# The last rows of a graph layer placed one by one between expert tiles, with VectorE making their products

## The chip, the core and the metric

The kernel runs on one core of a Trainium2 chip. The metric is the device time of one execution in microseconds (us), median over several runs. Five engines work side by side and wait for each other on semaphores: TensorE (PE; its weight loads are PEld), VectorE (DVE), ScalarE (ACT), GpSimd (POOL) and SyncE (SP), which only issues transfers. ACT and POOL issue transfers too; POOL's are the indirect ones, which gather or scatter rows by a list of row numbers.

## What is computed

One layer over 6250 nodes of 256 features: graph attention and linear attention are added to the nodes, then a mixture of experts is added. The last part of the reference, which the last stage finishes:

```python
x = x + gnn(xn, edges) + mix(xn)
xn = layernorm(layernorm(x)) * gamma + beta
logits = xn @ Wr + br                      # 8 experts
top_vals, top_idx = top_k(logits, 2)
w_full = softmax(top_vals) spread by top_idx
for e in range(8):
    h = gelu(xn @ W1[e] + b1[e], approximate=False)
    y = y + (h @ W2[e] + b2[e]) * w_full[..., e, None]
out = x + y
```

In the graph part each node's sum over its edges is divided by the sum of their weights; the node's own edge (row times its weight `w_self`) is added first.

## The kernel before, in words

Rows of nodes are worked on in rounds of up to 7 tiles of 128 rows (`SIZES`). A round adds a node's own part to its edge sums, divides, adds the base row, normalises, picks two experts, counts and sends each row to the experts' input lists in DRAM (`expert_in`). Seven rounds are done while the edges still run. The eighth, the **last round**, has 3 tiles and needs all edges; it stands in `tail_stage`, the last stage, which has the rest of the program between the end of the edges (2206 us) and the end.

The last stage works on `REST` = 28 expert tiles of 256 rows (28 others, the carried ones, were worked on earlier, their results are in `y_rows`). For tile n:

- SP loads its 256 rows (`rows_in(n)`, L2270) into one of 3 slots and the expert's weights, 1 MB (`weights(n)`, L2277 and L2278), into one of 3 slots; the slot comes free when `down(n - 3)` ends.
- PE turns the rows (`rows_across`, L2380), multiplies by W1 (`up`, L2392), by W2 (`down`, L2404). Its order is up(n), rows_across(n + 1), down(n - 1).
- ACT applies GELU (L2359).
- DVE scales the turned rows (`rows_back(n + 1)`, L2432 to L2436), and makes the result (`result(n - 1)`, L2448, L2450).
- POOL adds the result to the output in DRAM with two indirect scatters (`result(n)`, L2327). Before the first it waits for DVE's result and until both scatters of tile n - 1 have landed.

Beside that POOL gathers, for 35 tiles of 128 nodes, the two carried expert rows of each node (`early_rows(t)`, two gathers, L2317): one into its place, the other into one of `GS` slots; DVE adds them (`early_sum(t)`, L2453), and that frees the slot. POOL does `AHEAD` = 5 such pairs before `result(0)`, then those of `TILES_AFTER[n]` after `result(n)`: one pair, two after tiles 2, 5, 8 and 11, none after the last two. DVE adds the first five behind `result(2)`, and those of `TILES_AFTER[n]` behind `result(n + 3)` (`LAG`).

The last round's steps are numbers u of `part.scalar`, `part.vector` and `part.tensor`; `STEPS` says behind which tile each engine does which. ACT multiplies the 12 pieces of rows by `w_self` (4, L386) and, once DVE has added and inverted (5), by the inverse (6, L395); DVE adds the base row (7, L489) and takes moments (8, 9); 10 to 20 normalise, turn and make logits; 29 to 33 pick, count and give places; then POOL sends the 3 tiles behind `result(5)`, ACT clears the lists' ends (`pads`), and DVE makes the list of the last 17 tiles (`tile_list`); the tiles from `KNOWN` = 11 on need all of that. The edge sums of the last round come by 16 small transfers (`part.sums`, L285), 8 by SP (heads 0 and 1) and 8 by ACT; its rows by L291 and L292. SP stores the new rows (L299) after step 7, behind the loads of tile 3 and ahead of those of tile 4.

Of the kernel before, what the change touches and what calls it, by code (L numbers as in the profile page):

```python
# [14 lines left out]
ALU = mybir.AluOpType  # L15
# [188 lines left out]
class Round:  # L204


    def __init__(self, i, k=0, t=0, l=0, s=0, m=0, turned=False, spread=False):
        self.first, self.gt = sum(SIZES[:i]), SIZES[i]
        self.k, self.t, self.l, self.s, self.m, self.turned, self.spread = k, t, l, s, m, turned, spread
# [22 lines left out]
def rows_part(g, sems, ps):  # L232
# [239 lines left out]
    def vector(dve, own, r, u):  # L472
# [7 lines left out]
        if u == 5:  # L480
            dve.wait_ge(dev_ready, 3 * r.k + 1)
# [5 lines left out]
        elif u == 7:  # L487
            dve.wait_ge(dev_ready, 3 * r.k + 2)
# [9 lines left out]
        elif u == 11:  # L498
            dve.wait_ge(dev_ready, 3 * r.k + 3)
# [93 lines left out]
def tile_list(dve, own, g, count, tiles, partial):  # L593
# [5 lines left out]
    own.do(dve.tensor_tensor(room[:, :], taken[0:1, :], cap[0:1, :], ALU.subtract))  # L599
    own.do(dve.tensor_scalar(room_i[:, :], room[:, :], float(MT - 1 if partial else 0), None, ALU.add))  # L600
    own.do(dve.tensor_scalar(room_i[:, :], room_i[:, :], MT.bit_length() - 1, None, ALU.arith_shift_right))
    own.do(dve.tensor_copy(room[:, :], room_i[:, :]))
    own.do(dve.tensor_tensor(room[:, :], room[:, :], done[:, :], ALU.subtract))
    own.do(dve.tensor_tensor_scan(upto[:, :], unit[:, :], room[:, :], 0.0, ALU.mult, ALU.add))

    own.do(dve.tensor_scalar(coef[:, :], room[:, :], float(-MT), float(CAP), ALU.mult, ALU.add))
    own.do(dve.scalar_tensor_tensor(out=coef[:, 0:E - 1], in0=done[:, 1:E], scalar=float(MT), in1=coef[:, 0:E - 1],
                                    op0=ALU.mult, op1=ALU.add))
    own.do(dve.scalar_tensor_tensor(out=coef[:, :], in0=done[:, :], scalar=float(-MT), in1=coef[:, :], op0=ALU.mult, op1=ALU.add))
# [12 lines left out]
    own.do(dve.tensor_tensor(done[:, 1:E], done[:, 1:E], upto[:, 0:E - 1], ALU.subtract))  # L622

# [1541 lines left out]
def tail_stage(nc, g):  # L2165
# [11 lines left out]
    GS = 5  # L2177
    AHEAD = 5
    LAG = 4
    GATHERS_IN = [2] * GATHERED_TILES  # L2180
    TILES_AFTER, at_tile = {}, AHEAD
    for n in range(REST - 2):
        work = 0
        most = 4 if n in (2, 5, 8, 11) else 2
        while at_tile < GATHERED_TILES and work + GATHERS_IN[at_tile] <= most:
            work += GATHERS_IN[at_tile]
            TILES_AFTER.setdefault(n, []).append(at_tile)
            at_tile += 1
    assert at_tile == GATHERED_TILES
    last = Round(EARLY)  # L2190
    STEPS = {1: (4, 5, 6, 7, 8, 9), 2: (10, 11, 12), 3: (13, 14), 4: (15, 16, 17, 18, 19, 20), 5: (29, 30), 6: (31, 32, 33)}
    SENDS_AT = 5
    PADS_AT = max(STEPS) + 1
# [10 lines left out]
    with ExitStack() as ctx:  # L2204
# [28 lines left out]
        second = after_rows(GS * DIM).rearrange("p (s d) -> p s d", s=GS)  # L2233
# [14 lines left out]
        y_in += [Since(old["mix_loads"], 16 * old["MIX_LOADS"]), Since(sem("y_in"), 0)]  # L2248
# [14 lines left out]
        def _(sp):  # L2263
# [42 lines left out]
        def _(pool):  # L2306
# [5 lines left out]
            def early_rows(t):  # L2312
# [3 lines left out]
                for c in range(2 - GATHERS_IN[t], 2):  # L2316
                    pool.indirect_dma_start(  # L2317
                        out=second[:, t % GS, :] if c else early[:, t, :], out_offset=None, in_=y_rows[:, :],
                        in_offset=bass.IndirectOffsetOnAxis(ap=y_at[:, c, t:t + 1], axis=0)).then_inc(y_in[t % GS].sem, 16)

# [9 lines left out]
            for t in range(AHEAD):  # L2330
# [12 lines left out]
        def _(act):  # L2343
            part.sums(act, last, range(G_HEADS // 2, G_HEADS))
# [8 lines left out]
            for n in range(T):  # L2353
# [8 lines left out]
                for u in STEPS.get(n, ()):  # L2362
# [9 lines left out]
        def _(pe):  # L2372
# [35 lines left out]
            for n in range(T):  # L2408
                up(n)
                if n + 1 < T:  # L2410
# [105 lines left out]
```

## Time and profile before

| what | value |
|---|---|
| median of 3 runs | 2507.95 us (2502.75 to 2509.33) |
| the profiled execution's own time | 2508.31 us |
| its span in the profile | 2506.6 us |
| busy: PE / DVE / ACT / POOL | 1681.1 / 1336.9 / 824.1 / 1777.2 us |
| bytes moved by DMA | 483.96 MB, mean 193 GB/s |

The span is the time from the first to the last instruction of the trace; 1.7 us of the profiled time lie outside. The busy shares are means over stages with different limits. The edge stage, which takes most of the span, is untouched; what follows is read from 2214 us on, where the last stage begins.

### The profile page before, as it was taken

How to read it: one execution, taken by the hardware profiler on the slowest of the kernel's cores; microseconds unless marked ns; L12 is line 12 of the kernel's file. 1: busy time of each engine (PE TensorE's matmuls, PEld its weight loads, DVE VectorE, ACT ScalarE, POOL GpSimd, SP SyncE). 2: the span in 40 equal slices, each digit the busy share in tenths (PEclk: the TensorE clock that was granted, in tenths of full speed). 3: DMA queues.
4: the chain of work that ended last, by engine and by line, in shares of the span. 5: the costliest groups of instructions: out<-in, count | busy, mean ns of one | idle time of the engine just before them, and what ended most of it. 6: DMA issues, size and time to landing. Idle time of an engine off the chain costs nothing. (4 is left out here: it accounts for less than half of the span.)

```text
span 2506.6 us, 56941 instructions
## 1 busy us (share of the span) xinstructions
PE 1681.1 (67%) x18165; PEld 1346.5 (54%) x18165; DVE 1336.9 (53%) x4612; ACT 824.1 (33%) x2485; POOL 1777.2 (71%) x1803
## 2 busy tenths in 40 slices
PE   5677765666767546566566677776777776758992
PEld 4544444545555435445445456555666565647882
DVE  5644455556666444554644655655666645535443
ACT  3433331223333133143143254245343453422220
POOL 1577777777777777777777776677777777746773
PEclk9787775665666555555555577787797786779996
DMA  9577776645565554576576587588678866667886
GB/s 295 145 197 200 201 193 184 192 116 147 147 182 147 149 134 123 150 202 183 159 197 199 168 255 222 164 253 266 179 233 274 249 176 182 186 189 207 241 242 193
DMA packets 317808, 483.96 MB, mean 193 GB/s; under 512 B 77671, under 2 KB 241593, under 8 KB 312893
## 3 DMA queue, kind: packets, MB, share of 16 engines
q0 software_dynamic: 90960, 240.58, 36.0%
q1 hardware_dynamic: 217420, 231.15, 30.1%
q10 hardware_dynamic: 9120, 8.49, 1.0%
q8 instruction: 149, 2.44, 0.4%
q14 instruction: 159, 1.29, 0.2%
HBM read 403.01 MB, written 110.57 MB: 205 GB/s over the span
## 5 line engine op out<-in xcount | busy, mean ns | idle before, releaser
L1262 POOL DMA_INDIRECT region<-node_table,src_idx x1612 | 1571.8, 975 | 535.8 <-issue 462.9
L1456 PE MATMUL ps_p<-region 128*32 128x65 f32 x12896 | 385.5, 286 | 378.3 <-DVE region L1702 377.6
L1456 PEld LDWEIGHTS ps_p<-region 128*32 128x32 f32 x12896 | 298.0, 149 | 471.4 <-DVE region L1702 452.8
L1325 ACT ACTIVATE region<-ps_s,region 128x128 f32<-128x128 f32 x806 | 251.1, 363 | 474.8 <-PE ps_s L1436 471.0
L1702 DVE TENSOR_TENSOR region<-region,ps_p 128x512 f32<-128x512 f32 x403 | 277.0, 687 | 175.4 <-ACT ps_p L1330 98.6
L1441 PEld LDWEIGHTS ps_s<-region 128*128 128x128 f32 x1612 | 336.7, 274 | 60.1 <-issue 27.3
L1330 ACT ACTIVATE ps_p<-region 128x16 f32<-128x16 f32 x403 | 75.6, 188 | 877.8 <-DVE region L1696 872.6
L1436 PE MATMUL ps_s<-ident,region 128*128 128x128 f32 x403 | 163.0, 404 | 264.5 <-DVE region L1696 260.3
L1441 PE MATMUL ps_s<-region 128*128 128x32 f32 x1612 | 317.8, 331 | 3.2 <-ACT region L1325 2.4
L1695 DVE TENSOR_TENSOR region<-region,ps_s 128x32 f32<-128x32 f32 x403 | 74.7, 185 | 393.7 <-DMA region<-node_table,src_idx 338.8
L1436 PEld LDWEIGHTS ps_s<-ident,region 128*128 128x128 f32 x403 | 94.1, 234 | 288.1 <-DVE region L1696 282.9
L1710 DVE SCALAR_TENSOR_TENSOR acc<-ps_p,region,acc 128x65 f32 x806 | 192.9, 281 | 80.6 <-issue 58.0
L1688 DVE TENSOR_TENSOR region<-bm,drep 128x64 f32<-128x64 f32 x403 | 92.3, 229 | 164.3 <-issue 164.3
L2392 PE MATMUL ps_eu<-region 128*128 128x256 f32 x448 | 112.9, 410 | 22.6 <-DVE region L2436 16.6
L2327 POOL DMA_INDIRECT out_dram<-acc,rows_of x56 | 91.1, 1626 | 39.5 <-issue 37.6
L1685 DVE TENSOR_TENSOR region<-region 128x128 f32<-128x128 f32 x403 | 115.0, 285 | 0.5 <-DVE region L1678 0.3
L2392 PEld LDWEIGHTS ps_eu<-region 128*128 128x128 f32 x448 | 92.0, 208 | 39.4 <-DVE region L2436 18.1
L1472 PE MATMUL ps_x<-region 128*128 128x384 f32 x196 | 102.8, 660 | 0.0
L2317 POOL DMA_INDIRECT acc<-y_rows,acc x70 | 70.8, 1011 | 43.1 <-DVE acc L2453 22.1
L2404 PE MATMUL ps_ey<-region 128*128 128x256 f32 x448 | 101.3, 379 | 0.0
L2359 ACT ACTIVATE region<-ps_eu,b1s 128x256 f32<-128x256 f32 x112 | 46.6, 470 | 146.4 <-PE ps_eu L2392 146.3
L2404 PEld LDWEIGHTS ps_ey<-region 128*128 128x128 f32 x448 | 83.2, 190 | 10.3
(370 smaller groups left out, 2397.4 us busy)
## 6 DMA issues: line engine op xcount, KB each, us to landing
region<-in_W_dram SPq DMA_DIRECT2D x84, 512.0 KB, 5.5
expert_in<-run_rows SPq DMA_DIRECT2D x280, 130.0 KB
region<-node_table,src_idx POOLq DMA_INDIRECT x1612
acc<-in_W_dram SPq DMA_DIRECT2D x28, 512.0 KB
region<-expert_in SPq DMA_DIRECT2D x47, 260.0 KB, 5.1
acc<-base_rows SPq DMA_DIRECT2D x13, 896.0 KB, 7.1
qkv_rows<-region SPq DMA_DIRECT2D x49, 194.0 KB
y_rows<-acc SPq DMA_DIRECT2D x28, 256.0 KB
```

Source lines behind the costliest of these rows:

```text
L1262: pool.indirect_dma_start(out=rows[:, s, j, :], out_offset=None, in_=table[:, :], in_offset=bass.IndirectOffsetOnAxis(ap=src_idx[:, n * SU ...
L1325: m = act.activation(maskT[:, s % 2, k, :], ps_s[s % 2][:, 0:P], ACT.Copy, scale=here[:, k, at(n)])
L1436: pe.transpose(ps_s[s % 2][:, 0:P], mask[:, n % ML].rearrange("p j w -> p (j w)"), ident[:, :]).then_inc(maskT_ps, 1)
L1441: m = pe.matmul(ps_s[s % 2][:, 2 * P:2 * P + SUB * 8], maskT[:, s % 2, k, :], dsel[:, n % ML, k].rearrange("p j c -> p (j c)"), start=k == ...
L1456: m = pe.matmul(ps_p[s % 2][h * WIN:(h + 1) * WIN, 0:HC], wts[:, s % 2, j, h, :], rows[:, s, j, h * HC:(h + 1) * HC], start=j == 0, stop=j ...
L1472: m = pe.matmul(ps_x[2 + a % 2][:, 0:3 * HID], xT_tiles[:, a % XT, c, :], w_q[:, c, :], start=c == 0, stop=c == KC - 1)
L1685: own.step(dve.tensor_tensor(mask[:, n % ML], bcast(rel[:, bass.ds(n * SUB, SUB)], 2, WIN), bcast(win, 1, SUB), ALU.is_equal))
L1688: own.do(dve.tensor_tensor(dsel[:, n % ML], bcast(bm, 1, 2), bcast(drep[:, bass.ds(c, 2), :], 2, SUB), ALU.mult))
L1702: dve.tensor_tensor(wts[:, s % 2], bcast(mask[:, n % ML], 2, G_HEADS), bcast(ex_ps(s), 3, WIN), ALU.mult).then_inc(w_ready, 1)
L1710: m = dve.scalar_tensor_tensor(out=a, in0=ps_p[s % 2][:, 0:HC], scalar=here[:, k, at(n)], in1=a, op0=ALU.mult, op1=ALU.add)
L2392: m = pe.matmul(ps_u[2 * (n % 2) + f // 2][:, (f % 2) * MT:(f % 2 + 1) * MT], w1s[n % WS][:, c, f * P:(f + 1) * P], xeT[:, n % 2, c, :], s ...
L2404: m = pe.matmul(ps_y[n % 2][:, b * DIM:(b + 1) * DIM], hidT[:, n % 2, c, b * P:(b + 1) * P], w2s[n % WS][:, c, :], start=c == 0, stop=c == ...
```

## The change

Only `tail_stage`, the steps of a round that is `alone`, and `tile_list` (cut in two halves that run the same instructions) are changed.

- **Steps:** each engine has a table of its own, and PE and DVE have two places per tile: PE behind `up` (`PE_UP`) or behind `down` (`PE_DOWN`), DVE behind `rows_back` (`DVE_ROWS`) or behind `result` (`DVE_RESULT`).
- **Products:** steps 4 and 6 are gone from ACT; step 5 on DVE starts with one product by `w_self`, step 7 with one by the inverse. Step 11 then waits for the first count of `dev_ready`.
- **Slots:** 7 in place of 5 for gathered rows, 7 pairs ahead of `result(0)`; behind `result(n)` one pair for n up to 23, two for 9, 12, 15 and 18. DVE adds one pair behind each tile from tile 1 on (three each from tile 24).
- **Opening:** SP issues the weights of tile 2 behind the last round's rows and sums, and issues 4 of the sums instead of 8; ACT issues 12.

```diff
-            dve.wait_ge(dev_ready, 3 * r.k + 1)
+            if r.alone:
+                dve.wait_ge(row_in, rows_in_by(r))
+                weight = w_self[:, r.first * G_HEADS:(r.first + n) * G_HEADS].rearrange("p (t h) -> p t h", h=G_HEADS)
+                own.do(dve.tensor_tensor(num, num, bcast(weight, 3, HC), ALU.mult))
+            else:
+                dve.wait_ge(dev_ready, 3 * r.k + 1)
...
         elif u == 7:
-            dve.wait_ge(dev_ready, 3 * r.k + 2)
+            if r.alone:
+                own.do(dve.tensor_tensor(num[:, :, :, 0:F_HEAD], num[:, :, :, 0:F_HEAD], bcast(rl, 3, F_HEAD), ALU.mult))
+            else:
+                dve.wait_ge(dev_ready, 3 * r.k + 2)
...
-    GS = 5
-    AHEAD = 5
-    LAG = 4
+    GS = 7
     GATHERS_IN = [2] * GATHERED_TILES
-    TILES_AFTER, at_tile = {}, AHEAD
-    for n in range(REST - 2):
...
+    TILES_AFTER, at_tile = {}, GS
+    for n in range(REST - 4):
+        for _ in range(2 if n in (9, 12, 15, 18) else 1):
...
-    STEPS = {1: (4, 5, 6, 7, 8, 9), 2: (10, 11, 12), 3: (13, 14), 4: (15, 16, 17, 18, 19, 20), 5: (29, 30), 6: (31, 32, 33)}
+    PE_UP = {4: (15,), 5: (19,), 6: (31,)}
+    PE_DOWN = {3: (13,), 4: (17,)}
+    ACT_STEPS = {3: (10, 12, 13, 14), 4: (18,), 6: (31,)}
+    DVE_ROWS = {2: (7, 8), 3: (11,), 4: (16,), 5: (20, 29), 6: (32,)}
+    DVE_RESULT = {1: (5,), 2: (9,), 5: (30,), 6: (33,)}
...
             weights(1)
-            loads(2)
+            rows_in(2)
             part.sync(sp, last, 0)
-            part.sums(sp, last, range(0, G_HEADS // 2))
+            part.sums(sp, last, (0,))
+            weights(2)
...
-            for t in range(AHEAD):
+            for t in range(GS):
                 early_rows(t)
...
-            part.sums(act, last, range(G_HEADS // 2, G_HEADS))
+            part.sums(act, last, range(1, G_HEADS))
...
                 if n + 1 < T:
                     rows_back(n + 1)
+                for u in DVE_ROWS.get(n, ()):
+                    part.vector(dve, own, last, u)
+                if n == PADS_AT:
+                    tile_list(dve, own, g, LAST_LIST, list_at(g, len(LISTS)), True, (0,))
                 if n:
                     result(n - 1)
-                for u in STEPS.get(n, ()):
+                for u in DVE_RESULT.get(n, ()):
                     part.vector(dve, own, last, u)
...
-                if n == LAG - 1:
-                    for t in range(AHEAD):
-                        early_sum(t)
-                for t in TILES_AFTER.get(n - LAG, ()):
+                due = len(TILES_AFTER.get(n - 1, ())) if n < T - 4 else 3
+                for t in range(summed, min(summed + due, GATHERED_TILES)):
                     early_sum(t)
```

How the order moves, as the built programs have it. DVE behind the result of tile 0 (L2448 and L2450 before, L2470 and L2472 now), before:

```order
L2450 TENSOR_TENSOR acc<-region,gates 128x512 [waits dve_steps]
L484 TENSOR_TENSOR acc<-acc 128x780 [waits last_dev_ready]
L485 RECIPROCAL acc<-acc 128x12 [waits dve_steps]
L489 TENSOR_TENSOR acc<-acc 128x768 [waits dve_steps,last_dev_ready]
L493 BN_STATS acc<-acc 128x6 [waits dve_steps]
...
L2427 TENSOR_LOAD tile_expert [waits dve_steps]
L2427 ISA x2
L2432 ISA [waits xe_ps]
L2432 COPY b1s<-b1T 128x5
```

and now (L2475 is the first `early_sum`, L494 and L497 are step 7):

```order
L2472 TENSOR_TENSOR acc<-region,gates 128x512 [waits dve_steps]
L484 TENSOR_TENSOR acc<-acc,w_self 128x780 [waits last_row_in]
L489 TENSOR_TENSOR acc<-acc 128x780 [waits dve_steps]
L490 RECIPROCAL acc<-acc 128x12 [waits dve_steps]
L2475 TENSOR_TENSOR acc<-acc 128x256 [waits dve_steps,gathered1]
...
L2454 ISA [waits xe_ps]
L2454 COPY b1s<-b1T 128x5
...
L494 TENSOR_TENSOR acc<-acc 128x12x64
L497 TENSOR_TENSOR acc<-acc 128x768 [waits dve_steps]
```

`rows_back(3)` (L2432, now L2454) stood behind steps 5, 7, 8 and 9 and their two waits for ACT; now it stands behind step 5 and one `early_sum` alone. SP's opening, before:

```order
L2270 DMA xe<-expert_in 128x2x260
...
L2277 DMA region<-in_W_dram 128x2x512
L2278 DMA region<-in_W_dram 128x4x256
L291 DMA acc<-node_table 128x3x260
L292 DMA acc<-base_rows 128x3x256
L285 DMA acc<-acc 32x3x65 x8
L2266 TENSOR_LOAD tile_start [waits last_sent]
```

and now:

```order
L2289 DMA xe<-expert_in 128x2x260
L291 DMA acc<-node_table 128x3x260
L292 DMA acc<-base_rows 128x3x256
L285 DMA acc<-acc 32x3x65 x4
...
L2296 DMA region<-in_W_dram 128x2x512
L2297 DMA region<-in_W_dram 128x4x256
L2285 TENSOR_LOAD tile_start [waits last_sent]
```

The weights of tile 2 have moved behind the six transfers of the last round that SP still issues; the store L299 keeps its place behind the loads of tile 3.

## Rows read from the trace of the kernel before

**Rows 1.** Chain that ended last: start us, us, what.

```profile
2474.34 1.56 POOL out_dram L2327
...
2476.20 2.73 DMA out_dram<-acc,rows_of
...
```

**Rows 2.** Timeline of POOL, 2236 to 2268 us: start, length, instruction, [idle before].

```profile
2237.36 1.64 POOL L2327 DMA_INDIRECT out_dram<-acc,rows_of  x1 [0.31 <-issue]
...
2262.91 1.28 POOL L2317 DMA_INDIRECT acc<-y_rows,acc  x1 [22.06 <-DVE acc L2453]
2264.50 0.98 POOL L2317 DMA_INDIRECT acc<-y_rows,acc  x1 [0.31 <-issue]
2265.79 1.62 POOL L2327 DMA_INDIRECT out_dram<-acc,rows_of  x1 [0.30 <-issue]
...
```

**Rows 3.** Waits of POOL, 2214 to 2480 us: total us, times, longest.

```profile
POOL out_dram L2327 <- issue: 37.6, 54, 3.6
...
POOL out_dram L2327 <- DVE acc L2450: 1.9, 2, 1.6
```

**Rows 4.** Timeline of POOL: first scatters of results 5, 6, 8, 9, 12, 26.

```profile
2299.53 1.61 POOL L2327 DMA_INDIRECT out_dram<-acc,rows_of  x1 [0.62 <-issue]
...
2317.44 1.64 POOL L2327 DMA_INDIRECT out_dram<-acc,rows_of  x1 [0.30 <-issue]
...
2333.62 1.62 POOL L2327 DMA_INDIRECT out_dram<-acc,rows_of  x1 [2.10 <-issue]
...
2342.80 1.83 POOL L2327 DMA_INDIRECT out_dram<-acc,rows_of  x1 [0.43 <-issue]
...
2367.91 1.62 POOL L2327 DMA_INDIRECT out_dram<-acc,rows_of  x1 [0.30 <-issue]
...
2468.82 1.62 POOL L2327 DMA_INDIRECT out_dram<-acc,rows_of  x1 [0.30 <-issue]
...
```

**Rows 5.** Timeline of DVE: steps 5 and 7, `rows_back(3)`, first early sums, result 5.

```profile
2241.29 0.97 DVE L484 TENSOR_TENSOR acc<-acc 128x780 f32<-128x780 f32 x1 [7.93 <-ACT acc L386]
...
2245.62 0.96 DVE L489 TENSOR_TENSOR acc<-acc 128x768 f32<-128x768 f32 x1 [3.10 <-ACT acc L395]
...
2250.40 0.17 DVE L2432 COPY b1s<-b1T 128x5 f32 x1 [1.41 <-issue]
...
2262.22 1.76 DVE L2453 TENSOR_TENSOR acc<-acc 128x256 f32<-128x256 f32 x5
...
2291.83 0.69 DVE L2450 TENSOR_TENSOR acc<-region,gates 128x512 f32<-128x512 f32 x1
```

**Rows 6.** Timelines of ACT and SP: transfers issued in the opening.

```profile
2213.69 6.78 ACTq L285 DMA_DIRECT2D acc<-acc  x8
...
2222.32 10.41 SPq L285 DMA_DIRECT2D acc<-acc  x8
...
2248.76 0.41 SPq L2270 DMA_DIRECT2D region<-expert_in  x1
```

**Rows 7.** Timeline of PE: up of tiles 2, 3, 11 and 27.

```profile
2233.12 3.69 PE L2392 MATMUL ps_eu<-region 128*128 128x256 f32 x16 [1.33 <-issue]
...
2251.67 5.17 PE L2392 MATMUL ps_eu<-region 128*128 128x256 f32 x16 [8.74 <-DVE region L2436]
...
2334.07 3.62 PE L2392 MATMUL ps_eu<-region 128*128 128x256 f32 x16
...
2452.36 3.62 PE L2392 MATMUL ps_eu<-region 128*128 128x256 f32 x16
```

**Rows 8.** Landing of transfers by line: first POOL's L2327, then SP's L2270.

```profile
DMA to landing us min/median/max: 2.7/4.8/8.3
...
DMA to landing us min/median/max: 3.0/5.2/7.2
```

**Rows 9.** Stretches: us, busy by engine (instructions), PEclk, DMA share, GB/s.

```profile
2214.00:2238.00 24.00, 18.11 (x76) 14.54 (x74) 6.09 (x24) 4.52 (x9) 18.34 (x21) 0.86 0.95 304
2238.00:2334.00 96.00, 75.53 (x330) 64.30 (x331) 43.68 (x160) 30.23 (x75) 52.90 (x43) 0.88 0.76 207
```

More of the change, by code:

```diff
@@ L590, in wait, with tile_list @@
         eng.wait_ge(self.sem, self.base + n)
-def tile_list(dve, own, g, count, tiles, partial):
+def tile_list(dve, own, g, count, tiles, partial, parts=(0, 1)):
     taken, cap, done, ramp, unit = (g[k] for k in ("taken", "cap", "done", "ramp", "unit"))
@@ L598, in tile_list @@
     E = EXPERTS
[L599 to L609, printed above, removed]
+    if 0 in parts:
+        rooms_left(dve, own, g, partial)
+    if 1 not in parts:
+        return
     l3 = le[:, 0:count * E].rearrange("p (t e) -> p t e", e=E)
@@ L2176, in tail_stage @@
     MS = YS + 3
[L2177 to L2179 removed]
+    GS = 7
     GATHERS_IN = [2] * GATHERED_TILES
[L2181 to L2191 removed]
+    TILES_AFTER, at_tile = {}, GS
+    for n in range(REST - 4):
+        for _ in range(2 if n in (9, 12, 15, 18) else 1):
+            if at_tile < GATHERED_TILES:
+                TILES_AFTER.setdefault(n, []).append(at_tile)
+                at_tile += 1
+    assert at_tile == GATHERED_TILES
+    last = Round(EARLY, alone=True)
+    PE_UP = {4: (15,), 5: (19,), 6: (31,)}
[3 more added lines that the diff above has]
+    DVE_RESULT = {1: (5,), 2: (9,), 5: (30,), 6: (33,)}
     SENDS_AT = 5
[L2193 removed]
+    PADS_AT = 7
     assert SENDS_AT < KNOWN - 3 and PADS_AT < KNOWN - 3
@@ L2232, in after_rows @@
             return v if dt == F32 else v.bitcast(dt)
-        second = after_rows(GS * DIM).rearrange("p (s d) -> p s d", s=GS)
+        second = [after_rows(DIM) for _ in range(5)] + [carve(DIM) for _ in range(GS - 5)]
         y_at = g["place_buffers"]["y_at"]
@@ L2247, in tail_stage @@
         y_in = [Since(old["gathered"][i], 64 * len(range(i, BLOCKS, old["SL"]))) for i in (1, 2, 3)]
-        y_in += [Since(old["mix_loads"], 16 * old["MIX_LOADS"]), Since(sem("y_in"), 0)]
+        y_in += [Since(old["mix_loads"], 16 * old["MIX_LOADS"])] + [Since(sem(f"y_in{i}"), 0) for i in range(GS - 4)]
         early_done, sum_done = Since(old["gdiag"], 1), Since(old["smax_ready"], 1)
@@ L2317, in early_rows @@
                     pool.indirect_dma_start(
-                        out=second[:, t % GS, :] if c else early[:, t, :], out_offset=None, in_=y_rows[:, :],
+                        out=second[t % GS] if c else early[:, t, :], out_offset=None, in_=y_rows[:, :],
                         in_offset=bass.IndirectOffsetOnAxis(ap=y_at[:, c, t:t + 1], axis=0)).then_inc(y_in[t % GS].sem, 16)
@@ L2361, in _ @@
                 m.then_inc(hid_ready, 1)
-                for u in STEPS.get(n, ()):
+                for u in ACT_STEPS.get(n, ()):
                     part.scalar(act, last, u)
@@ L2409, in _ @@
                 up(n)
+                for u in PE_UP.get(n, ()):
+                    part.tensor(pe, last, u)
                 if n + 1 < T:
@@ L2413, in _ @@
                     down(n - 1)
-                for u in STEPS.get(n, ()):
+                for u in PE_DOWN.get(n, ()):
                     part.tensor(pe, last, u)
@@ L2452, in early_sum @@
                 y_in[t % GS].wait(dve, 16 * sum(GATHERS_IN[t % GS:t + 1:GS]))
-                dve.tensor_tensor(early[:, t, :], early[:, t, :], second[:, t % GS, :], ALU.add).then_inc(early_done.sem, 1)
+                dve.tensor_tensor(early[:, t, :], early[:, t, :], second[t % GS], ALU.add).then_inc(early_done.sem, 1)
             rows_back(0)
+            summed = 0
             for n in range(T):
```

32 lines of the change are left out of this document (23 added, 9 removed).

## The prediction

> **What bounds the kernel now.** I read the chain that ended last first. It leads back over the last tile's scatters to POOL, and over POOL's previous result [rows 1]: the end is set by when POOL hands in its 28th result, not by PE. So the second view is POOL's timeline. POOL hands in result 0 at 2237.36 us, starts its second scatter 1.9 us later, and then stands still for 22.06 us, until DVE's first early sum frees a slot; result 1 starts at 2265.79 [rows 2]. From there on it never starves. The wait table [rows 3] has 37.6 us of idle time ahead of scatters put down to "issue"; 0.3 of each is POOL's own gap between two instructions, 16 us over 54, and the other 21 us stand ahead of first scatters. The kernel says what that is: `result(n)` waits for the landing of `result(n - 1)`, whose scatters take 4.8 us in the median [rows 8]. DVE's results are not it: result 5 was ready at 2292.52, and POOL took it up at 2299.53 [rows 4, 5]. The 1.9 us put down to DVE [rows 3] are small either way.
>
> So two things make the last stage's time: when POOL gets past the 22 us stop, and what one result costs from then on. The second I price by what POOL does between two results:
>
> - one pair of gathers: 7.21 us late in the stage (2367.91 to 2468.82, 14 results) and 8.09 us early, where other transfers land (2317.44 to 2333.62, two results) [rows 4];
> - two pairs: 9.18 us (2333.62 to 2342.80) [rows 4];
> - two pairs and the six sends of the last round: 17.91 us (2299.53 to 2317.44) [rows 4], so the sends cost 17.91 - 9.18 = 8.73;
> - no pair: 5.52 us (2468.82 to 2474.34) [rows 1, 4].
>
> By these prices the kernel before, from result 1, is 7 x 8.09 + 17.91 + 3 x 9.18 + 14 x 7.21 + 5.52 = 208.5 us; the rows say 2474.34 - 2265.79 = 208.55 [rows 1, 2]. The late and early means were read from this very stretch, so this shows only that nothing is missing from the sum.
>
> Why the stop is 22 us long is told by DVE's and PE's timelines. The first early sum stands behind `result(2)`, at 2262.22 [rows 5], and DVE could not get there: step 5 waited 7.93 us for ACT's products, step 7 another 3.10 us, and `rows_back(3)` came only at 2250.40 [rows 5]; PE had stood 8.74 us before `up(3)` [rows 7].
>
> **The change part by part.** *The first early sum.* It moves from behind `result(2)` to behind step 5 at tile 1. Step 5 now needs only the sums' landing. In the trace before DVE gets ACT's 12 products at 2241.29 [rows 5]; step 6, which is 12 as well, let DVE wait 3.10, so some 3 us for either, and the sums landed near 2238. They were issued by ACT in 6.78 us for 8 and by SP in 10.41 us for 8, which ended at 2232.7 [rows 6]. Now SP issues 4, some 5 us less, ahead of the weights, and ACT 12, some 3.4 us more, so they should land earlier, about 2231; I keep 2238 as the late bound. Then product and sum take 0.97 each by the same shape [rows 5], the inverse 0.2 (an estimate), one early sum 0.35 (five take 1.76 [rows 5]): at 2234 to 2241 the slot is free. POOL comes for it later still: 14 gathers ahead of `result(0)` in place of 10 are 4 x (0.98 + 0.30) = 5.1 us more [rows 2], so result 0 starts at 2242.5, ends 3.85 us on, and tile 7's gather finds its slot free from 2246.3. The stop of 22.06 us goes.
>
> *Result 1.* It needs the landing of result 0 (second scatter issued at 2244.4, plus 4.8: 2249.2 [rows 8]), POOL's own pair (2248.9), and DVE's result of tile 1. For the last, the weights of tile 2 are what is late next: SP issues them behind the last round's rows and sums now, in a stretch whose DMA share is 0.95 already [rows 9]. Before, `up(2)` started at 2233.12, with 1.33 us of idle time that no engine ended, which is those weights [rows 7]. I add 4 us, with 0 and 11 as ends: 0 if the order inside the queue does not matter, 11 if the weights queue for all of SP's 10.41 us. From 2237: `up` 3.7 [rows 7], turning at most 0.9 (four instructions of the size of `up`'s sixteen or less), `rows_back` 1.3 to the end of its scaling (2250.40 to 2251.67 [rows 5, 7]) and 0.4 more (an estimate), step 7 two times 0.96, step 8 some 1.2 (half of what steps 8 and 9 took from 2246.58 to 2250.40 less 1.41 of idle time), result two times 0.69 [rows 5]: 2248. So result 1 starts at 2249.5 (2249 to 2255), against 2265.79: 16.3 us earlier.
>
> *From result 1 to result 27.* Two pairs more lie ahead of it, so 27 pairs remain in place of 29, and in other places: eight results with one pair up to result 9, at 8.09 (64.7) and the sends (8.7); four with two pairs, 9.18 (36.7); eleven with one, 7.21 (79.3); three with none, 5.52 (16.6). Together 206.0, against 208.55. Result 27 starts at 2455.5 in place of 2474.34: 18.8 us earlier. The ends of this term: the early eight at 7.21 give 7 us more; the three without a pair at 7.21, since PE still loads weights beside two of them, take 5 us.
>
> *PE must keep ahead.* The store of the new rows stands ahead of tile 4's rows on SP. Step 7 ended at 2246.58 and those rows were issued at 2248.76, 2.2 us on [rows 5, 6], and take 5.2 to land [rows 8]. With step 7 at 2245.4, tile 4's rows are there at 2252.8, and `up(4)` starts at some 2257. Seven tiles at PE's pace of 7.39 (2334.07 to 2452.36, 16 tiles [rows 7]) and some 4 to 8 us for the moved steps and for late weights bring `up(11)` to 2313 to 2317, where it was 2334.07; 16 more bring `up(27)` to 2431 to 2435, before 2452.36. `up`, two `down` of the same sixteen instructions and the result are three times 3.62 and 1.4 [rows 5, 7], so PE and DVE end at 2443 to 2447, 8 us ahead of POOL. Tiles 2 to 5 are closer: there POOL may wait 1 or 2 us for DVE. I take 1.
>
> *The products on DVE.* Two instructions of 0.96 or 0.97 [rows 5] replace ACT's, whose 24 instructions leave 6 us of ACT free that nobody waits for. On DVE they lie in tiles 1 and 2, where it waits for PE anyway. While five early sums ran on DVE, a gather of POOL beside them took 1.28 us, and the next 0.98 [rows 2, 5]: 0.3 us for each product that meets a POOL instruction, 0.6 in all. The Trainium skill's page "SBUF — State Buffer", section "Who interferes with whom", says that a VectorE instruction with two inputs in SBUF blocks a GpSimd instruction that reads SBUF. By that rule the products cost POOL up to their length, 1.9 us, and the time would be 1.3 us longer than with the row's price; the trace shows a part of it only.
>
> *At nothing:* the tables for PE and ACT (the same instructions at places between tiles, covered by the 8 us that PE leads), the halves of `tile_list` (same instructions, 4 us of DVE at tile 7, in the lead as well), ACT's four more issues (3.4 us, GELU of tile 0 then ends near 2227.5, `down(0)` starts near 2228).
>
> **Sum:** 18.8 - 1 - 0.6 = 17 us. From the profiled execution's 2508.3 that is 2491; the median before is 2507.95, 0.4 below it. I predict 2490.5.
>
> **Rivals.**
>
> *Transfers are the bound (2500).* What SP loads earlier makes other loads later. For it: the opening's DMA share of 0.95, and 0.76 up to 2334 [rows 9], which would rise when the stretch gets shorter. If weights are 11 us late, result 1 starts at 2255, and if five of the later results with one pair cost 8.09 as well: 17 - 5.5 - 4.4 = 7, so 2501. The Trainium skill's page "DMA: Bandwidth & Descriptors", section "Issuing engines are not separate DMA queues", says that transfers of all engines share the same 16 DMA engines, so that issuing from another engine saves only issue time. By it the sums that ACT takes over land no sooner, which fits this rival; no run here shows it yet.
>
> *POOL gets short waits (2481).* If landings are quick, a result with one pair costs what POOL itself needs, 6.6 to 6.7 (two scatters of 1.6, two gathers of 1, gaps of 0.3). Nineteen results then save 0.55 to 1.4 each, and PE's 2447 becomes the bound, with 4 us of POOL behind: 26 to 28 us, 2481.
>
> *Landings fall into the weight loads (2517).* The other side. Each result frees a weight slot at the same moment, so SP issues 1 MB when DVE's result is ready. Before, POOL came 7 us late to each result, past that load; now it is close behind. The scatter's longest landing is 8.3, 3.5 over the median [rows 8]. If each of the 26 results cost 1.7 us more (half of that), 44 - 17 = 27 us slower would be the most, and a third of it, 9 us slower, is likelier, since POOL falling back takes it out of the load again: 2517. It decides from 0.65 us a result on; the early price of 8.09 against 7.21 shows that 0.9 is possible.
>
> *The stop stays (2508).* If the sums land past 2246 on a full queue, the first early sum is late and POOL stops as before, only elsewhere. Against it: 8 us between 2238 and 2246.
>
> **How the numbers follow.** Forecast 0.52, transfers 0.20, short waits 0.15, landings 0.07, the stop stays 0.06. About 0.3% (7.5 us) is what a measurement of this kernel can tell from no change. Faster: forecast, short waits and most of the transfers case, 0.82; the rest of that case and the stop that stays, 0.11; slower 0.07. The range goes from below the short waits, 2477, to past the transfers case, 2503; the landings case, the stop and tails lie outside.
>
> **What would show it.** Right: POOL's wait for the early sum of 22 us is gone, result 1 starts at 2247 to 2255, `rows_back(3)` near 2242, `up(11)` at 2313 to 2317, POOL never waits long for DVE past tile 6, and from result 1 to result 27 some 206 us pass. Wrong: result 1 past 2258, a one-pair result above 8 us past tile 11, or the last wait of the stage being PE's.

## The result, and the profile after

| | kernel before | changed kernel |
|---|---|---|
| median | 2506.01 us (19 runs, 2496.89 to 2511.61) | 2495.91 us (19 runs, 2488.17 to 2502.84) |
| profiled execution: its time / span | 2508.31 / 2506.6 us | 2491.62 / 2489.9 us |

The ratio is 0.9959, with an interval of [0.9948, 0.9971]: 10.1 us, 0.41%, faster. The predicted 2490.5 us is 5.4 below the median and 1.1 below the profiled execution.

The profiled execution makes the forecast look better than it was. The edge stage, whose code is the same, ended 3.6 us earlier in it: the first `rows_across` of the last stage starts at 2213.72 us before and at 2210.16 now (2208.5 to 2218.7 over all profiles of this study). So from here on a **stage clock** is used: microseconds since that instruction. Result 27's first scatter starts at 2474.34 - 2213.72 = 260.6 before, and 2457.55 - 2210.16 = 247.4 now. The last stage gained 13.2 us, not 17.

The chain that ended last still leads over the last tile's scatters to POOL, as in [rows 1]:

```profile
2457.55 1.55 POOL out_dram L2347
...
2459.40 2.72 DMA out_dram<-acc,rows_of
```

Timeline of POOL, changed kernel, in place of [rows 2] (start, length, instruction, idle before):

```profile
2239.60 1.65 POOL L2347 DMA_INDIRECT out_dram<-acc,rows_of  x1 [0.30 <-issue]
2241.55 1.57 POOL L2347 DMA_INDIRECT out_dram<-acc,rows_of  x1 [0.30 <-issue]
2243.43 1.02 POOL L2337 DMA_INDIRECT acc<-y_rows,acc  x1 [0.30 <-issue]
2244.75 0.98 POOL L2337 DMA_INDIRECT acc<-y_rows,acc  x1 [0.30 <-issue]
2249.83 1.62 POOL L2347 DMA_INDIRECT out_dram<-acc,rows_of  x1 [4.10 <-issue]
...
2257.93 1.62 POOL L2347 DMA_INDIRECT out_dram<-acc,rows_of  x1 [2.00 <-DVE acc L2472]
...
2266.57 1.62 POOL L2347 DMA_INDIRECT out_dram<-acc,rows_of  x1 [2.53 <-DVE acc L2472]
...
2274.87 1.62 POOL L2347 DMA_INDIRECT out_dram<-acc,rows_of  x1 [2.19 <-DVE acc L2472]
...
2282.86 1.62 POOL L2347 DMA_INDIRECT out_dram<-acc,rows_of  x1 [1.89 <-DVE acc L2472]
...
2308.53 1.80 POOL L2347 DMA_INDIRECT out_dram<-acc,rows_of  x1 [4.26 <-issue]
...
2326.84 1.62 POOL L2347 DMA_INDIRECT out_dram<-acc,rows_of  x1 [3.94 <-issue]
```

The stop of 22.06 us is gone: behind result 0 (2239.60) POOL gathers at once. Result 1 starts at 2249.83. The 4.10 us of idle time ahead of it are the landing of result 0. Then comes what the prediction had put at 1 us: results 2, 3, 4 and 5 each wait for DVE, 8.6 us in the four rows from 2257.93 to 2282.86. The last two rows are results 7 and 9, which wait for the landing of the result before: DVE had them ready 9 and 7 us earlier.

Timeline of DVE, in place of [rows 5]:

```profile
2231.46 0.97 DVE L484 TENSOR_TENSOR acc<-acc,w_self 128x780 f32<-128x780 f32 x1
...
2233.85 0.43 DVE L2475 TENSOR_TENSOR acc<-acc 128x256 f32<-128x256 f32 x1
2238.28 0.17 DVE L2454 COPY b1s<-b1T 128x5 f32 x1 [4.01 <-PE ps_ex L2400]
...
2243.55 0.69 DVE L2472 TENSOR_TENSOR acc<-region,gates 128x512 f32<-128x512 f32 x1
```

Step 5 no longer waits, the first early sum comes at 2233.85 in place of 2262.22, `rows_back(3)` at 2238.28 in place of 2250.40, and result 1 is ready at 2244.2, 5.6 us before POOL takes it.

Timeline of PE, in place of [rows 7]: the turning of tile 4's rows, then up of tiles 4, 8, 9, 10, 11 and 27 (the last number but one is the count of instructions):

```profile
2249.65 1.12 PE L2400 MATMUL ps_ex<-ident,region 128*128 128x128 f32 x4 [4.61 <-DMA region<-expert_in]
...
2255.70 3.62 PE L2412 MATMUL ps_eu<-region 128*128 128x256 f32 x16
...
2287.41 3.62 PE L2412 MATMUL ps_eu<-region 128*128 128x256 f32 x16
...
2297.89 5.16 PE L2412 MATMUL ps_eu<-region 128*128 128x256 f32 x16 [2.97 <-issue]
...
2309.46 3.69 PE L2412 MATMUL ps_eu<-region 128*128 128x256 f32 x16 [2.52 <-issue]
...
2319.00 3.69 PE L2412 MATMUL ps_eu<-region 128*128 128x256 f32 x16 [0.89 <-issue]
...
2438.20 3.62 PE L2412 MATMUL ps_eu<-region 128*128 128x256 f32 x16
```

PE's longest wait is now for tile 4's rows, which SP issues behind the store of the new rows; and from up(8) to up(11) it takes 31.6 us where three tiles at its pace of 7.39 take 22.2. SP's timeline shows what is short there, the weights of tiles 9 and 10, and then the rows of tile 11:

```profile
2287.76 0.38 SPq L2296 DMA_DIRECT2D region<-in_W_dram  x1
...
2295.09 0.37 SPq L2296 DMA_DIRECT2D region<-in_W_dram  x1
2295.57 1.42 SPq L2297 DMA_DIRECT2D region<-in_W_dram  x1
2310.42 0.37 SPq L2289 DMA_DIRECT2D xe<-expert_in  x1
```

The weights of tiles 9 and 10 are issued 10 and 14 us before up(9) and up(10) start, while POOL's six sends land; no engine ended those two waits, and the turned rows were ready before, so they were for weights. Then SP stands until 2310 for the sends and the lists. Stretches, in place of [rows 9], with the same columns:

```profile
2214.00:2238.00 24.00, 19.46 (x76) 15.84 (x76) 6.89 (x20) 5.63 (x12) 18.51 (x19) 0.83 1.01 343
2238.00:2334.00 96.00, 84.00 (x402) 72.09 (x401) 47.47 (x175) 26.76 (x57) 60.94 (x49) 0.96 0.87 231
...
2285.00:2322.00 37.00, 29.79 (x134) 24.80 (x134) 16.65 (x60) 5.86 (x14) 25.28 (x21) 0.95 0.93 253
```

The opening runs at a DMA share of 1.01 (0.95 before) and the 96 us behind it at 0.87 (0.76), with PE 84.0 us busy in place of 75.5 and a granted clock of 0.96 in place of 0.88 (nearly all of it at the upper level, 2.4 GHz), with PE standing less.

### The profile page after: what moved, and what is told of

Read it like the earlier page. It is cut to its first block and busy times, and to the rows that moved or that the text cites. A ratio compares the mean times of both kernels' runs of the same rounds, so it can differ in the third digit from the quotient of the medians.

```text
span 2489.9 us, 56919 instructions
## 1 busy us (share of the span) xinstructions
PE 1681.0 (68%) x18165; PEld 1343.6 (54%) x18165; DVE 1337.9 (54%) x4614; ACT 818.6 (33%) x2461; POOL 1774.9 (71%) x1803
## 5 line engine op out<-in xcount | busy, mean ns | idle before, releaser
L1349 ACT ACTIVATE ps_p<-region 128x16 f32<-128x16 f32 x403 | 75.5, 187 | 883.3 <-DVE region L1715 879.2
L2412 PEld LDWEIGHTS ps_eu<-region 128*128 128x128 f32 x448 | 88.3, 200 | 29.8 <-issue 13.2
L458 PE MATMUL ps_x<-acc 128*128 128x260 f32 x140 | 73.5, 621 | 8.7 <-ACT region L424 5.1
```

Source lines behind the costliest of these rows:

```text
L2412: m = pe.matmul(ps_u[2 * (n % 2) + f // 2][:, (f % 2) * MT:(f % 2 + 1) * MT], w1s[n % WS][:, c, f * P:(f + 1) * P], xeT[:, n % 2, c, :], s ...
```

## The experiments

Each compares with the kernel before on the same chip. The table gives stage clocks of one profiled execution each: DVE's first early sum, result 1 on POOL, up(4) and up(11) on PE, the end of DVE's last result, the start of result 27 on POOL.

| kernel | early sum | result 1 | up(4) | up(11) | DVE's last | result 27 |
|---|---|---|---|---|---|---|
| before | 48.5 | 52.1 | 47.3 | 120.4 | 250.7 | 260.6 |
| changed | 23.7 | 39.7 | 45.5 | 108.8 | 240.1 | 247.4 |
| slots and pairs alone | 35.5 | 41.4 | 48.0 | 115.2 | 248.4 | 255.7 |
| steps alone | 43.6 | 46.9 | 42.5 | 105.7 | 244.2 | 258.6 |
| products on ACT | 22.7 | 39.6 | 45.3 | 106.2 | 237.7 | 245.3 |
| opening undone | 26.0 | 38.7 | 44.4 | 105.8 | 238.8 | 250.3 |
| one gather | 23.1 | 36.6 | 46.6 | 108.8 | 238.8 | 245.6 |
| store later | 24.3 | 36.5 | 41.3 | 104.1 | 235.5 | 243.7 |
| pairs early | 22.9 | 36.4 | 47.3 | 108.3 | 239.8 | 247.8 |
| both | 22.7 | 38.8 | 42.0 | 105.0 | 235.7 | 243.6 |
| small weights | 23.7 | 39.6 | 45.5 | 109.7 | 239.4 | 244.8 |
| changed, again | 23.4 | 39.7 | 45.9 | 109.0 | 241.7 | 252.6 |
| store later, again | 23.8 | 42.1 | 39.8 | 102.6 | 236.1 | 243.3 |
| both, again | 24.3 | 37.7 | 40.8 | 103.1 | 234.1 | 242.1 |

The changed kernel stands there twice: its two executions agree to 0.4 us up to up(11) and differ by 5.2 at result 27. So a difference of 2 or 3 us at result 27 between single executions decides little by itself, and the 13.2 us that the last stage gained are 8.0 in the second execution (260.6 less 252.6).

**Slots and pairs alone.** The kernel before with the new slots, pairs and places of the early sums; steps, products and opening as before.

```diff
-    GS = 5
-    AHEAD = 5
-    LAG = 4
+    GS = 7
...
```

> The kernel before with the seven slots, the seven pairs ahead of result 0 and the new places of pairs and early sums, nothing else: steps, products and the opening as before. Stage clock: from the first turning of rows on PE (L2380 before) to the start of result 27's first scatter on POOL; before 260.6 us, after the change 247.4 us. Theory (POOL's chain of results sets the end, and its 22 us stop was the loss): the first early sum now stands behind steps 4 to 9 at tile 1, some 36 us into the stage, about when POOL asks for the slot; what is late next is DVE's result of tile 1, 40 us into the stage as before; result 1 starts at 41 (before 52.1, after 39.7), the stage clock reads 248 to 251, and the time is 9 to 12 us below before (ratio about 0.996). Rival (the gain is PE's and DVE's, from steps that no longer stand in a row on DVE): slots alone leave the stage clock at 257 to 261 and the ratio at 0.999 to 1.001.

Measured: 2505.11 us (10 runs), ratio 0.9986 [0.9976, 0.9997]. The stop goes and result 1 comes at 41.4, but only 4.9 us of the 10.7 that result 1 gained are left at result 27: 255.7 lies between the 248 to 251 expected and the rival's 257 to 261, and the ratio nearly at the rival's. What the expectation missed is in POOL's waits from 2214 to 2480 us:

```profile
POOL out_dram L2323 <- issue: 30.0, 48, 3.0
...
POOL out_dram L2323 <- DVE acc L2446: 15.8, 5, 6.7
POOL out_dram L2323 <- DMA out_dram<-acc,rows_of: 8.1, 3, 3.4
```

POOL now waits for DVE's results, 15.8 us in place of 1.9 [rows 3]: it starts results 1 to 5 1.0 us after DVE has them, and results 6 to 9 1.5 to 1.9. PE's waits for DVE are nearly those of before (16.6 us in 4 there):

```profile
PE ps_eu L2388 <- DVE region L2432: 15.9, 3, 8.9
```

They had been hidden behind POOL's stop; with the stop gone they hold POOL up.

**Steps alone.** The changed kernel with 5 slots, 5 pairs ahead and the old places of pairs and early sums.

```diff
-    GS = 7
+    GS = 5
+    AHEAD = 5
+    LAG = 4
...
```

> The changed kernel with the slots undone: five slots, five pairs ahead of result 0, the first five early sums behind result 2, pairs and sums at the places of before. Steps, products and opening as changed. Theory: the stop stays, a little shorter, since DVE gets to result 2 at 46.8 us into the stage in place of 48.6: result 1 starts at 49 to 51, POOL's wait for the early sum is 18 to 22 us, and the stage clock reads 256 to 259, 2 to 5 us below before (ratio 0.998 to 0.999). Rival (the steps bring the gain): the stage clock reads 247 to 250 and the ratio 0.996.

Measured: 2506.56 us (10 runs), ratio 0.9991 [0.9978, 1.0004]. PE is ahead (up(11) at 105.7, better than the changed kernel's 108.8), and the end stays at 258.6, as expected. Timeline of POOL: the old stop is there, 16.09 us long (18 to 22 were expected).

```profile
2253.35 1.02 POOL L2341 DMA_INDIRECT acc<-y_rows,acc  x1 [16.09 <-DVE acc L2479]
...
2255.96 1.62 POOL L2351 DMA_INDIRECT out_dram<-acc,rows_of  x1 [0.30 <-issue]
```

From result 1 on POOL follows DVE's results at 8 to 22 us. So one half is worth 0.14%, the other nothing that can be told, and both together 0.41%. The two medians' gains add up to 4.1 us (2507.88 less 2505.11, and less 2506.56), the change gives 10.1: two chains, POOL's and PE's, were nearly equally late, and the end is the later of them.

**Products on ACT.** The changed kernel with the products back on ACT, as steps 4 and 6.

```diff
-    last = Round(EARLY, alone=True)
+    last = Round(EARLY)
-    ACT_STEPS = {3: (10, 12, 13, 14), 4: (18,), 6: (31,)}
+    ACT_STEPS = {1: (4, 6), 3: (10, 12, 13, 14), 4: (18,), 6: (31,)}
```

> The changed kernel with both products of the last round back on ACT (steps 4 and 6, behind GELU of tile 1), all else as changed. Theory: POOL comes for tile 7's slot later than DVE's first early sum even so, and DVE's result of tile 1 is some 1 to 3 us later at most: the stage clock reads 247 to 250 against 247.4 after the change, the ratio to before 0.996 to 0.997. Rival (the products on DVE are what took the wait away): DVE waits 3 us for each product again, rows_back(3) and all behind it come 5 us or more later, and the stage clock reads 252 to 256.

Measured: 2494.67 us (5 runs), ratio 0.9945 [0.9926, 0.9964]; result 27 at 245.3, and DVE waits for neither product. This part of the change is worth nothing that can be measured.

**Opening undone.** The changed kernel with the weights of tile 2 ahead of the last round's rows, and 8 sums on SP and 8 on ACT.

```diff
-            rows_in(2)
+            loads(2)
             part.sync(sp, last, 0)
-            part.sums(sp, last, (0,))
-            weights(2)
+            part.sums(sp, last, range(0, G_HEADS // 2))
...
-            part.sums(act, last, range(1, G_HEADS))
+            part.sums(act, last, range(G_HEADS // 2, G_HEADS))
```

> The changed kernel with the opening as before: SP issues the weights of tile 2 ahead of the last round's rows and issues 8 of the 16 sums, ACT the other 8. Theory: the order in SP's queue moves up(2) and the sums by some us in opposite ways, and neither is what POOL waits for: the stage clock reads 246 to 250. Rival (the opening's transfers are the bound): up(2) comes 2 us or more earlier into the stage than the 22.2 us after the change, but DVE waits 3 to 6 us for the sums at step 5, and the stage clock is over 251 or under 245.

Measured: 2496.89 us (5 runs), ratio 0.9952 [0.9932, 0.9971]. up(2) starts at 18.8 in place of 22.2, and DVE waits 3.1 us for the sums at step 5, both as the rival has it, but it does not matter: up(4) moves by 1.1, and the median stands at that of the changed kernel. Result 27 at 250.3, 11.5 behind DVE's last, comes from results 20 to 22, which cost 8.8 to 9.8 us each with one pair, as in the second profile of the changed kernel below.

**One gather.** The changed kernel without the first gather of the 28 pairs that follow results: it leaves out 28 gathers.

```diff
-    GATHERS_IN = [2] * GATHERED_TILES
+    GATHERS_IN = [2] * GS + [1] * (GATHERED_TILES - GS)
```

> The changed kernel with the first of the two gathers left out for the carried tiles from 7 on (28 of 70 gathers; of those nodes one carried expert row is not added). Stage clock: first turning of rows on PE to the start of result 27's first scatter; after the change 247.4 us, DVE's last result 240.1. Theory now (two chains: tiles on PE and DVE, results on POOL, the end takes the later, and POOL runs some 7 us behind DVE because its own work and landings fill the whole tile): POOL's own work per result falls by 1.3 us, it falls behind less, and result 27 starts 2 to 5 us after DVE's result: stage clock 241 to 245. Rival (PE's chain alone sets the end, POOL's distance is fixed by the landing of the scatters): 246 to 248.

Measured: 2498.16 us (one run; its stage began at 2218.65), result 27 at 245.6. POOL has 28 x 1.3 = 36 us less to do, and the end comes 1.8 us earlier, between the two expectations and less than two executions of one kernel differ by. The time turns into idle time ahead of scatters, 45.6 us where the changed kernel has 20.9 in the same window. POOL's waits from 2330 to 2465 us:

```profile
POOL out_dram L2347 <- issue: 45.6, 36, 5.2
```

POOL still follows DVE at 5 to 8 us from result 9 on. So its gathers do not hold it back on their own: without them it waits for the landing of the result before.

**Store later.** The changed kernel, SP storing the new rows behind the loads of tile 4 in place of tile 3, so that tile 4's rows don't queue behind the wait for step 7.

```diff
-                if n == XS:
+                if n == XS + 1:
                     part.sync(sp, last, 7)
```

> The changed kernel with the store of the last round's rows (SP, behind the loads of tile 3) behind the loads of tile 4 instead. Theory: the rows of tile 4 are there when PE asks, up(4) comes at 40 to 42 us in place of 45.5, and since POOL waits for DVE in tiles 2 to 5 (1.0 us behind DVE's result there) results 2 to 5 come 3 to 4 us earlier as well: stage clock 243 to 245, ratio to before 0.993 to 0.995. Rival (late weights around tiles 9 to 11, where the lists' ends are cleared, take it back): up(11) at 107 to 109 as after the change (108.8), stage clock 246 to 248.

Measured: 2489.74 us (6 runs), ratio 0.9944 [0.9921, 0.9967]. PE's wait for tile 4's rows (4.6 us) is gone; up(4) comes 4.2 us earlier, result 5 3.5 and result 27 3.7. In this execution what PE gains reaches the end almost whole, although POOL's chain ends last. The median by itself shows no gain over the changed kernel, which was not measured beside it: against the kernel before, 0.9944 lies within the interval of the changed kernel's second set below, 0.9940 [0.9926, 0.9954].

**Pairs early.** The changed kernel with the second pairs behind results 1 to 4 instead of 9, 12, 15 and 18.

```diff
-        for _ in range(2 if n in (9, 12, 15, 18) else 1):
+        for _ in range(2 if n in (1, 2, 3, 4) else 1):
```

> The changed kernel with the four places of two pairs behind results 1 to 4 in place of 9, 12, 15 and 18. Theory: there POOL waits for DVE anyway, so they cost 1 us each at most, and late each saves 2 to 2.5: POOL's chain is some 5 us shorter, DVE's last result stays at 240, and the stage clock reads 243 to 246. Rival (POOL stays 7 us behind DVE whatever it does): 246.5 to 248.5. The other side: the gathers fall into the opening's full transfers, up(4) to up(6) come 2 us later, 249.

Measured: 2488.61 us (6 runs), ratio 0.9938 [0.9917, 0.9958], with result 27 at 247.8, as the rival has it and no earlier than in the changed kernel. The four early pairs cost POOL 4.7 us up to result 5 (77.4 in place of 72.7), about the 1 us each that was expected; from result 9 to 27 POOL takes 130.9 us where it took 130.7 with the pairs there, so there they save nothing. The median is low, but so is the kernel before in this set (2504.55 us), and the ratio is hardly below that of the changed kernel's second set, 0.9940.

**Both.** The later store and the early pairs.

> Both edits: store behind the loads of tile 4, two pairs behind results 1 to 4. Theory of two chains: both get shorter, stage clock 239 to 243, ratio to before 0.992 to 0.994, below either alone. Rival (one chain alone sets the end): no shorter than the better of the two alone.

Measured: 2485.97 us (7 runs), ratio 0.9931 [0.9904, 0.9958]; result 27 at 243.6, as with the later store alone and short of the 239 to 243 expected.

**Small weights.** Why does POOL, which waits for DVE up to result 5, follow it at 5 to 10 us to the end? Here SP loads 64 KB in place of 512 KB per transfer from tile 14 on.

```diff
-                sp.dma_start(w1s[s], g["W1"][bass.ds(e, 1)].rearrange("o (c p) f -> p (o c) f", p=P)).then_inc(w_in[s], 16)
...
+                if n >= 14:
+                    sp.dma_start(w1s[s][:, 0:1, 0:128], g["W1"][bass.ds(e, 1), 0:P, 0:128].rearrange("o p f -> p o f")).then_inc(w_in[s], 16)
...
```

> This kernel leaves work out: the changed kernel, but from tile 14 on SP's two weight loads bring 64 KB each in place of 512 KB, so the last 14 tiles are computed with parts of older weights. PE, DVE, ACT and POOL do the same instructions. In the changed kernel POOL follows DVE's results at 7 to 10 us from result 6 to the end; DVE's last result comes 240.1 us after the start of the last stage and result 27 at 247.4. Theory: POOL stays behind because the landing of its scatters falls into the weight loads that SP issues while they land; without these loads a result with one pair costs what POOL itself needs, 6.5 us, the distance falls from 9.2 at result 13 to 1 to 4 us by result 24, and result 27 starts at 242 to 244.5, the last result of DVE at 238.5 to 240.5. Rival: the landing of the scatters takes its time whatever SP loads, or POOL's own instructions fill the cycle; the distance at results 20 to 24 stays at 7 to 9, result 27 at 246 to 248.

Measured: 2494.52 us (one run), result 27 at 244.8: 2.6 us earlier than in the changed kernel, between the two expectations. The row of the stretch from 2334 us on, of the changed kernel:

```profile
2334.00:2452.00 118.00, 114.23 (x552) 98.82 (x550) 52.52 (x155) 25.15 (x60) 87.54 (x68) 1.00 0.81 220
```

and with small weights, whose last stage began 5.6 us later:

```profile
2334.00:2452.00 118.00, 118.00 (x578) 103.87 (x577) 53.57 (x162) 26.84 (x64) 92.02 (x72) 1.00 0.59 126
```

With the DMA share at 0.59 in place of 0.81, a result with one pair costs 6.4 to 6.9 us, steadily, and one with two pairs 9.2. But the distance to DVE shrinks little, from 8.9 us at result 19 to 5.4 at result 24 (10.3 to 7.6 in the changed kernel). Up to there the reason is arithmetic: from result 9 to 18 every third result has two pairs, 2 x 6.5 + 9.2 = 22.2 us of POOL for three tiles, and PE's pace is 3 x 7.39 = 22.2. POOL has nothing to catch up with. So either thing may be enough to keep it behind: its own pairs here, landings in One gather. The 2.6 us are one execution against one, and their size is not settled. Where it falls behind stands in the changed kernel's POOL timeline, the first and the last of six sends between results 5 and 6:

```profile
2286.66 0.99 POOL L344 DMA_INDIRECT expert_in<-acc  x1 [0.30 <-issue]
...
2293.73 1.55 POOL L344 DMA_INDIRECT expert_in<-acc  x1 [0.30 <-issue]
```

They cost 8.9 us, and result 6 starts 7.7 us after DVE has it, where result 5 started 1.0 after.

**Changed, again; store later, again; both, again.** Three kernels in the same session on one chip.

> The changed kernel itself once more, on the same chip as the two that follow, so that these can be set against it. Every theory: ratio 0.995 to 0.997 to the kernel before.

> The changed kernel with the store of the new rows behind the loads of tile 4 instead of tile 3, once more, beside the changed kernel. Theory: PE's chain and POOL's chain are both shortened, as in the first run (result 27 at 243.7 after the start of the stage against 247.4), so it is 3 to 5 us faster than the changed kernel in the median: ratio 0.993 to 0.995. Rival: the gain of one profiled execution was its spread, and the median stands within 1.5 us of the changed kernel.

> The later store and the second pairs behind results 1 to 4, once more, beside the changed kernel and the later store alone. If two chains of nearly the same length set the end, the early pairs add nothing to the later store: within 1 us of the kernel with the later store alone. Rival (POOL's chain alone): 2 to 4 us faster than it.

Measured, with the kernel before at 2508.43 us (11 runs): the changed kernel 2494.85 (6 runs), 0.9940 [0.9926, 0.9954]; the later store 2489.81 (6 runs, 2487.21 to 2498.15), 0.9932 [0.9918, 0.9947]; both 2484.49 (5 runs, 2481.86 to 2488.86), 0.9909 [0.9895, 0.9923]. All five runs of both lie below all six of the changed kernel (2490.30 to 2498.39), so this version beats the two kernels of the study. The later store is 5.0 us below the changed kernel, as expected, but the two ranges overlap, and six runs against six do not settle it; the stage clocks, 243.7 and 243.3 against 247.4 and 252.6, point the same way. The early pairs bring 5.3 us more in the median, against the expectation of 1, and 3.8 in the earlier session, and against 0.1 and 1.2 in the stage clocks; these ranges overlap as well.

The second execution of the later store also shows that its gain need not pass through result 5. First scatters of results 5 and 9 on POOL, and result 5 on DVE:

```profile
2283.57 1.62 POOL L2347 DMA_INDIRECT out_dram<-acc,rows_of  x1 [2.65 <-issue]
...
2321.47 1.62 POOL L2347 DMA_INDIRECT out_dram<-acc,rows_of  x1 [0.62 <-issue]
```

```profile
2275.43 0.69 DVE L2472 TENSOR_TENSOR acc<-region,gates 128x512 f32<-128x512 f32 x1
```

Result 1 is late there (42.1), and POOL takes result 5 7.5 us after DVE has it, at 73.7 on the stage clock, 1.0 later than in the changed kernel. The gain comes behind that: results 5 to 9 take 37.9 us in place of 44.0.

A possible reason for the gain by early pairs is in this second profile of the changed kernel, where result 27 comes at 252.6. First scatters of results 20 to 22 on POOL:

```profile
2415.35 1.62 POOL L2347 DMA_INDIRECT out_dram<-acc,rows_of  x1 [3.09 <-issue]
...
2424.50 1.62 POOL L2347 DMA_INDIRECT out_dram<-acc,rows_of  x1 [3.05 <-issue]
...
2433.48 1.62 POOL L2347 DMA_INDIRECT out_dram<-acc,rows_of  x1 [2.63 <-issue]
```

Three results with one pair cost 9 us each, because landings were longer (the landing view has 4.7, 5.4 and 6.3 us as shortest, median and longest from 2410 to 2435), and the distance grew from 10.2 to 15.4 us; at result 27 it is still 10.9. In the three executions with early pairs the distance stays between 6.8 and 9.2 us from result 9 to 24; with the pairs late and full weights it grows to 15 or 16 in two of six executions. That fits a POOL that can make up for long landings when its second pairs are done, but it is argued from single executions, not shown: the medians leave open how often it happens.

## Why the prediction was right or wrong

- **The stop of 22 us goes**: right. Slots and pairs alone take it away, steps alone keep 16.09 us of it. The rival in which it stays, or only moves, falls.
- **Result 1 at 2249.5**: 2249.83, and the stage clock says 39.7 where the forecast meant 35.8. The term that was mis-sized is result 0's landing: 4.8 us from the issue of its second scatter, where the trace has 2241.55 to 2249.83 less POOL's gap of 0.3, 8.0 us. The landing view itself gives 7.4 for this scatter, near the upper end of [rows 8], while the DMA share was 0.87 (2241.5 to 2250). It was worth little, since results 2 to 5 wait for DVE: in the kernels with result 1 at 36.4 and 36.6, result 27 comes at 247.8 and, with 28 gathers less, 245.6.
- **Weights of tile 2, +4 us**: up(2) at 22.2 against 19.4 before, +2.8; putting them back moved nothing at the end.
- **Results 1 to 27 in 206.0 us, and 1.6 for waits**: 207.7 us. The sum held in part by luck. From result 1 to 9 it took 77.0 us where the terms have 73.4 (64.7 and 8.7), and from there to result 27 130.7 where they have 132.6. Results 2 to 5 cost 8.0 to 8.6, near the 8.09 taken, but because DVE's results came at that pace; results 7 to 9 cost 10.4, 8.3 and 10.0 (8.09 taken), by the landings of results 6 and 8; results 13 to 24 cost 6.4 to 7.6 with one pair (7.21 taken), and 9.0 to 9.3 with two (9.18 taken).
- **"POOL may wait 1 or 2 us for DVE. I take 1"**, and **"PE and DVE end at 2443 to 2447, 8 us ahead of POOL"**: these are the parts that failed. POOL waited 8.6 us for results 2 to 5. On the stage clock up(11) was forecast at 99 to 103 and came at 108.8, and DVE's last result, forecast at 229 to 233, at 240.1. The forecast allowed 4 to 8 us for moved steps and late weights up to tile 11; PE lost 9.4 us (31.6 less 22.2) between up(8) and up(11) alone. The kernel before had lost as much there (31.3 us), so it could have been read from its trace. The 7 us by which DVE leads POOL at the end came as forecast, but they are not the slack that the forecast took them for: from slots alone to the changed kernel DVE's last result comes 8.3 us earlier (248.4 to 240.1), and result 27 with it, 8.3 (255.7 to 247.4); with the later store the two come 4.6 and 3.7 earlier. How they are tied is only partly seen. In the changed kernel POOL takes result 5 1.0 us after DVE, the sends put it 7.7 behind, and it does not catch up; but in the second execution of the later store the gain arose behind result 5, so what ties the two there stays open.
- **Products at 0.6 us of POOL**: the gathers that started at 2231.30 and 2232.68, beside step 5, took 1.07 and 1.58 us where their neighbours took 0.95: 0.75 us for some 2.3 us of DVE's two-input work beside them. The Trainium skill's page "SBUF — State Buffer", section "Who interferes with whom", says that such work contends with a GpSimd instruction that reads SBUF, by an exclusive lock; taken for a gather, it would let these two stand for that whole time, and the trace shows a third of it. The same section infers that it leaves the making of a transfer's descriptors alone, and the trace shows more than nothing. Putting the products back on ACT changed nothing at the end.
- **The rivals.** *Transfers* (2500): PE does wait for weights between up(8) and up(11), at a DMA share of 0.93, but the kernel before loses as much there; whether the long landing of result 0 belongs to this rival no run shows. *Short waits* (2481) did not come, since POOL was not the only chain (its price for POOL's own work, 6.6 to 6.7 us, is 6.4 by its own terms, and the shortest one-pair result of the changed kernel took 6.41); with the later store and the early pairs the kernel comes to 2484.49. *Landings in the weight loads* (2517): without these loads the last 14 tiles ended 2.6 us earlier in one execution, 0.2 a result, far from the 0.65 at which it decides, and within what two executions of one kernel differ by.

The forecast for the profiled execution, 2491, was met at 2491.62 by luck: the last stage was 4.0 us longer than forecast (3.9 at result 1, 0.1 from there to result 27), and the untouched edge stage had ended 3.6 us earlier. In the medians of 19 runs each the gain is 10.1 us and not 17; the last stage gained 13.2 us in one execution of the changed kernel and 8.0 in the other.

## What to carry to other kernels

When a chain of waits leads to one engine, do not take the time by which another ends earlier for slack: look for the place where the two last met, and make the other one earlier or later to see whether the end follows. Undo a change by halves before crediting either: here one half was worth 0.14%, the other nothing that could be measured, and both 0.41%. Work that an engine may do at any time is best tried where that engine waits for others anyway; here it cost 1.2 us a pair there, and whether it saved more later is not settled.

## What the runs showed of the hardware

- The same small transfers cost their issuer very different times: SP took 10.41 us for 8 sums before [rows 6], 9.80 with the opening undone and 2.73 for 4 in the changed kernel, ACT 6.78 for 8 and 9.17 for 12. Right behind POOL's last send, SP's issue of a weight load took 1.63 us before and 1.42 now, instead of 0.41.
- A 1 MB weight load was waited for 10 to 14 us after its issue while six sends landed (DMA share 0.93), although a tile's loads otherwise keep up with a pace of 7.39 us.
- The landing of accumulating scatters does not follow the DMA share alone: in the second profile of the changed kernel its median is 4.3 us from 2335 to 2410 us, at a share of 0.87, and 5.4 from 2410 to 2435, at 0.81.
- Of the 70 gathers in the changed kernel's trace, the seven that took longer than 1.03 us (1.05 to 1.58) all lie beside an instruction of DVE with two inputs in SBUF; the 38 with none or next to none beside them took 1.01 at most. Not every gather beside one takes longer.
